# Tail phases of a graph network: eight PSUM banks in turn, and a chunk's one-hot load issued ahead of the store of the chunk two back

**Profiler page.** How to read it: one execution, slowest core, us unless ns; L and a number is a source line. 1 busy time by engine, 2 the same in 40 slices (tenths; PEclk the granted TensorE clock), 3 DMA queues, 4 the chain that set the end, 5 groups by cost and what they waited for, 6 DMA issues and landing times.

```text
span 17670.2 us, 484246 instructions
## 1 busy us (share of the span) xinstructions
PE 11587.6 (66%) x137166; PEld 9227.4 (52%) x137167; DVE 12564.8 (71%) x42970; ACT 9079.8 (51%) x30201; POOL 9152.5 (52%) x9997
## 2 busy tenths in 40 slices
PE   4976777777774534555554666777776666777775
PEld 3666666666664532333333665555554665555554
DVE  6777777777771116888887677777777667777777
ACT  0077777777772324555553333555554333555554
POOL 0077777777777775555552002555554002555554
PEclk9977777777776665555555887555555887555555
DMA  1000000000008974555553665444443666444444
GB/s 58 0 3 2 2 2 2 2 2 2 2 3 307 349 256 157 188 186 184 185 187 101 223 229 197 143 143 144 143 144 109 207 229 202 144 144 143 144 142 128
DMA packets 1087008, 2269.86 MB, mean 128 GB/s; under 512 B 281027, under 2 KB 683843, under 8 KB 961092
## 3 DMA queue, kind: packets, MB, share of 16 engines
q1 hardware_dynamic: 811716, 1842.86, 30.8%
q0 software_dynamic: 273536, 407.45, 9.3%
HBM read 1445.60 MB, written 804.09 MB: 127 GB/s over the span
## 4 chain that ended last, share of the span: by engine, by line
issue 23%; POOL 19%; PE 8%; DMA 5%; DVE 4%; SPq 1%; DVEq 1%; POOLq 0%; ACT 0%; ACTq 0%
POOL arena L714 12%; POOL arena L704 7%; PE bank L1771 5%; DMA arena<-tail_one_hots 5%; PE bank L1847 1%; DVE arena L1264 1%; PE bank L1813 1%; PE bank L1803 1%; DVE arena L1447 1%; PE bank L1887 0%; DVEq L1450 0%; DVE arena L1259 0%; SPq L565 0%; ACT arena L807 0%; DVE arena L1388 0%
## 5 line engine op out<-in xcount | busy, mean ns | idle before, releaser
L714 POOL DMA_INDIRECT arena<-tail_rows,idx_c x2904 | 2875.1, 990 | 3357.2 <-DVE idx_c L1291 2708.6
L678 POOL DMA_INDIRECT sorted_records<-arena x3232 | 3454.3, 1069 | 1861.3 <-DVE arena L1149 994.6
L1847 PE MATMUL bank<-arena 128*128 128x65 bf16 x34560 | 2384.1, 242 | 2079.4 <-POOL arena L704 1953.0
L1847 PEld LDWEIGHTS bank<-arena 128*128 128x128 bf16 x34560 | 1973.8, 129 | 3040.9 <-issue 1650.3
L704 POOL TENSOR_TENSOR arena<-arena 128x260 bf16<-128x260 f32 x2880 | 1811.5, 629 | 2855.4 <-DVE arena L1447 2815.1
L851 ACT ACTIVATE arena<-arena,expo 128x65 f32<-128x65 f32 x11520 | 3036.6, 334 | 11.7
L1771 PE MATMUL bank<-arena 128*128 x34560 | 2130.1, 233 | 1230.0 <-DMA arena<-tail_one_hots 504.0
L768 ACT ACTIVATE arena<-arena 128x98 bf16<-128x98 bf16 x9696 | 2775.5, 374 | 0.0
L1388 DVE CUSTOM_DVE_ANT_0 arena<-bank,arena 128x512 bf16<-128x512 f32 x2880 | 1983.6, 689 | 1109.7 <-PE bank L1813 766.6
L1771 PEld LDWEIGHTS bank<-arena 128*128 128x128 bf16 x34560 | 2026.0, 114 | 1334.5 <-issue 1302.9
L807 ACT COPY arena<-bank 128x256 f32<-128x256 f32 x2880 | 1077.8, 374 | 2280.8 <-PE bank L1771 2266.2
(11 more groups left out here) (271 smaller groups left out, 18520.0 us busy)
## 6 DMA issues: line engine op xcount, KB each, us to landing
tail_rows<-arena SPq DMA_DIRECT2D x360, 1056.0 KB
arena<-tail_one_hots SPq DMA_DIRECT2D x240, 1024.0 KB, 7.2
arena<-head_one_hots SPq DMA_DIRECT2D x240, 1024.0 KB, 6.5
arena<-edge_one_hots SPq DMA_DIRECT2D x960, 256.0 KB, 3.0
arena<-tail_lo_rows SPq DMA_DIRECT2D x120, 1024.0 KB
tail_one_hots<-arena SPq DMA_DIRECT2D x120, 1024.0 KB
arena<-head_lo_rows SPq DMA_DIRECT2D x120, 1024.0 KB
head_one_hots<-arena SPq DMA_DIRECT2D x120, 1024.0 KB, 9.4
```

The lines of the kernel that those rows point to most:

```text
L678: g.indirect_dma_start(out=rec_d, out_offset=bass.IndirectOffsetOnAxis(ap=dest8[k][:, s:s + 1], axis=0), in_=rec8[k][:, 4 * s:4 * s + 4], ...
L714: g.indirect_dma_start(out=gin[u * CH + n], out_offset=None, in_=rows_d, in_offset=bass.IndirectOffsetOnAxis(ap=idx_c[u % 2][:, n:n + 1], ...
L1847: ins = t.matmul(banks[5 + n % 2][:, 0:W0], edge_oh[n // 2][:, (n % 2 * R + r) * P:(n % 2 * R + r + 1) * P], cut, start=r == 0 and k == 0, ...
```

**Starting point.**

| | before |
|---|---|
| median of 3 executions | 17,693.07 us (17,686.61 to 17,699.57) |
| the profiled execution | 17,672.13 us, its span 17,670.2 us |
| TensorE matmul / weight load busy | 66% / 52% |
| VectorE busy | 71% |
| ScalarE busy | 51% |
| GpSimd busy | 52% |
| granted TensorE clock, mean | 0.653 of full speed |
| HBM traffic | 1,445.60 MB read, 804.09 MB written |
| tail phase 0 | about 5,394 to 6,510 us of the span |
| tail phases 1 and 2 | about 9,725 to 10,844 us and 13,730 to 14,854 us |

**Computes.**

```python
def agg(emb):
    a_input = jnp.concatenate([emb[head], emb[tail]], axis=-1)
    h = a_input @ fc_w.T + fc_b
    e = jnp.sum(h * rel_e, axis=-1)
    e = jnp.where(e > 0, e, LEAKY_SLOPE * e)
    m = jax.ops.segment_max(e, head, num_segments=N)
    ex = jnp.exp(e - m[head])
    denom = jax.ops.segment_sum(ex, head, num_segments=N)
    w = ex / denom[head]
    agg_emb = jax.ops.segment_sum(emb[tail] * w[:, None], head, num_segments=N)
    return agg_emb + emb

x = x + _L0_gnn_ref(relu(layernorm(x)), edge_weight, ...)   # one softmax-weighted sum of xn[col]
for _ in range(2):                                          # N_HOPS, on relu(layernorm(x))
    emb = agg(emb)
    emb = emb / jnp.maximum(norm(emb), EPS)
```

**Modification.** The banks are used eight in turn instead of four, and the waits of TensorE for a free bank go back eight groups instead of four. On SyncE chunk 0 is loaded ahead of the loop; in turn c the load of chunk c + 1 is issued and then the store of chunk c - 1, where it was the load of chunk c and then that store. The load waits for the same thing as before (the matmuls, in phase 0 the build, of the chunk two before the loaded one).

```diff
                 def load(c, i, u):
                     if p == 0:
-                        at_least(sp, t_built, c - 1)
+                        if not first(c, 2):
+                            sp.wait_ge(t_built, c - 1)
                         sp.dma_start(tail_raw[u], ...).then_inc(t_raw_in[u], 16)
                     else:
-                        sp.wait_ge(t_mm, QG * p + CH * (c - 1))
+                        if not first(c, 2):
+                            sp.wait_ge(t_mm, QG * p + CH * (c - 1))
                         sp.dma_start(tail_oh[p][u], toht_d[bass.ds(c * P, P), :]).then_inc(t_oh_in[u], 16)
...
                 def one(i):
                     for u in range(2):
                         c = 2 * i + u
-                        load(c, i, u)
+                        if not is_int(c, CHUNKS - 1):
+                            load(c + 1, i + u, 1 - u)
                         if not is_int(c, 0):
                             store(c - 1, 1 - u)
                 sp.wait_ge(t_begin, p + 1)
+                load(0, 0, 0)
                 rounds(sp, TAIL_ROUNDS, one)
...
                             a.copy(tail_out[p][u][...],
-                                   banks[n % 4][:, 0:R * width]...,
+                                   banks[n][:, 0:R * width]...,
                                    ).then_inc(t_evac, 1)
...
                         v.tensor_tensor(tail_sel[...],
-                                        banks[n % 4][:, 0:R * XW]...,
+                                        banks[n][:, 0:R * XW]...,
                                         toh[:, n * R:(n + 1) * R, :], ALU.mult).then_inc(t_sel, 1)
...
                         for n in range(CH):
                             grp = CH * c + n
-                            at_least(pe, t_evac, QG * p + grp - 3)
+                            at_least(pe, t_evac, QG * p + grp - 7 if not is_int(c, 0) else 0)
                             if p:
-                                at_least(pe, t_sel, QG * (p - 1) + grp - 3)
+                                at_least(pe, t_sel, QG * (p - 1) + grp - 7 if not is_int(c, 0) else 0)
                             for r in range(R):
                                 for k in range(3):
-                                    ins = t.matmul(banks[n % 4][...],
+                                    ins = t.matmul(banks[n][...],
```

More of the change, by code:

```diff
@@ L807, in one @@
                             a.copy(tail_out[p][u][:, n * RW:n * RW + R * W0].rearrange("p (r c) -> p r c", c=W0)[:, :, 0:D],
-                                   banks[n % 4][:, 0:R * width].rearrange("p (r c) -> p r c", c=width)[:, :, 0:D],
+                                   banks[n][:, 0:R * width].rearrange("p (r c) -> p r c", c=width)[:, :, 0:D],
                                    ).then_inc(t_evac, 1)
@@ L1259, in select @@
                         v.tensor_tensor(tail_sel[:, n * R * RELS:(n + 1) * R * RELS].rearrange("p (r t) -> p r t", t=RELS),
-                                        banks[n % 4][:, 0:R * XW].rearrange("p (r c) -> p r c", c=XW)[:, :, D:XW],
+                                        banks[n][:, 0:R * XW].rearrange("p (r c) -> p r c", c=XW)[:, :, D:XW],
                                         toh[:, n * R:(n + 1) * R, :], ALU.mult).then_inc(t_sel, 1)
@@ L1765, in one @@
                             grp = CH * c + n
-                            at_least(pe, t_evac, QG * p + grp - 3)
+                            at_least(pe, t_evac, QG * p + grp - 7 if not is_int(c, 0) else 0)
                             if p:
-                                at_least(pe, t_sel, QG * (p - 1) + grp - 3)
+                                at_least(pe, t_sel, QG * (p - 1) + grp - 7 if not is_int(c, 0) else 0)
                             for r in range(R):
                                 for k in range(3):
-                                    ins = t.matmul(banks[n % 4][:, r * width:(r + 1) * width],
+                                    ins = t.matmul(banks[n][:, r * width:(r + 1) * width],
                                                    tail_oh[p][u][:, (n * R + r) * P:(n * R + r + 1) * P],
```

**Outcome.** The kernel now needs 2.3% less time.

The changed kernel took 17,287.26 us (median of four executions, 17,261.22 to 17,296.77), beside 17,693.85 us (17,686.61 to 17,699.57) for the kernel before on the same chip. The ratio is 0.9771, 95% interval 0.9756 to 0.9785: 407 us less. The profiled execution took 17,296.21 us.

A forecast was written before the change was run, and what follows sets the result against it. VectorE was to become the bound of tail phases 1 and 2, DMA engines just under it: 240 x (9.26 - 7.0) = 542 us saved, nothing from phase 0, giving 17,150 us, range 17,070 to 17,380 us.

The forecast's parts named there:

- the buffer is free when the matmuls end, and only SyncE's program order makes the load late: Tail phases 1 and 2: load c stands behind the store of c-2; reordering removes TensorE's 4.07 us wait every second chunk.
- 7.0 us a chunk, since VectorE becomes the bound at 6.57 us: Tail phases 1 and 2: chunk falls from 9.26 to 7.0 us, VectorE's 6.57 plus 0.4 us, saving 542 us.
- the matmuls at 5.5 us: Tail phases 1 and 2: TensorE's matmuls take about 5.5 us a chunk, below VectorE's 6.57 us.
- The 0.4 us added for late landings: Tail phases 1 and 2: 0.4 us a chunk added because store and load would nearly fill each chunk.
- load and store in one queue delay each other, near 8 us a chunk: Tail phases 1 and 2: chunk stays near 8 us, 17,390 us in all; called more likely than the clock loss, no chance given.
- a wait for a bank: Tail phases 1 and 2: TensorE waits 0.87 us a chunk for banks VectorE reads; eight banks let it run ahead.
- VectorE works 6.57 us a chunk: Tail phases 1 and 2: VectorE's busy time, 709 us over 108 chunks, taken as what each chunk needs.
- phase 0 is bound by the DMA engines, so nothing is gained there: Tail phase 0: DMA share 1.00 at 349 GB/s, so earlier issue only lengthens the queue; no saving counted.
- denser matmuls bring the granted clock down to 0.50: Tail phases: TensorE's clock falls from 0.86, 96 matmuls take about 9.5 us, 17,740 us in all; called unlikely, no chance given.

**Why the prediction was right, and where it was off.**

**The main cause.** The kernel got faster because the load of a chunk's one-hots is no longer issued behind the store of the chunk two back, which waits for VectorE's reduction. Before, the load was issued 4.1 us after its buffer had come free, and TensorE stood still for 4.07 us before every second chunk until it landed (219.7 us in a stretch of 1,000 us, 2.03 us a chunk); after, the load is issued 0.2 us after its buffer comes free, and this wait is absent. Of the 1.7 us that a chunk got shorter, 0.9 us came off TensorE's gaps altogether (2.90 to 1.97 us a chunk, as TensorE's read of tile numbers, which half of the time lay hidden in the wait, now shows in full) and 0.8 us off its matmuls, which ran more of the time at the higher clock. With the new order alone and four banks the kernel took 17,317.75 us where the kernel before took 17,653.20 us (ratio 0.9808, interval 0.9791 to 0.9824), and with the eight banks alone 17,658.88 us (1.0003, 0.9994 to 1.0013). The whole change gave 0.9771 (0.9756 to 0.9785). The order is the cause; the banks add a little on top of it, 0.25 us a chunk (7.85 to 7.60 us; the two intervals lie just apart), and nothing without it.

**The step "the buffer is free when the matmuls end, and only SyncE's program order makes the load late".** Right. A load also lands sooner, 4.9 us after its issue where it was 7.2 us; it used to be issued 0.6 to 1.0 us behind a store of 1,056 KB, and now stands some 3 us ahead of one.

**The term "7.0 us a chunk, since VectorE becomes the bound at 6.57 us".** This is the term that was off, in size and in what it names as the bound: the chunk takes 7.60 us, and 240 chunks give 400 us, not 542 us. The time of 17,287 us lies in the range of 17,070 to 17,380 us but 137 us above the point. VectorE isn't the bound: cutting its reduction from 1.82 to 0.99 us shortened the chunk by 0.10 us at most. TensorE is: its matmuls (5.59 us a chunk) and its gaps (1.97 us) add up to the whole chunk of 7.57 us. I had priced the matmuls at 5.5 us, which was right, and the gaps at nothing. The 0.4 us added for late landings paid for something that didn't come either: no wait for the one-hots is left. That the time still lies in the range is in part luck: the range reached up to a chunk of 8 us for loads that land late, and what filled it was TensorE's register read, which the prediction didn't have.

**The rival "load and store in one queue delay each other, near 8 us a chunk".** It didn't come. The chunk of 7.60 us is not far from it, but the loads landed sooner than before, and TensorE waited for none.

**What the gaps are.** At the head of a chunk TensorE reads eight tile numbers from SBUF into registers, and no matmul behind the read starts before it has ended. The trace has the read as an instruction of its own, of 1.93 us or more, that starts 0.2 to 0.5 us before the last matmul of a chunk ends; the next matmul starts 0.3 to 0.5 us after it. With the numbers read once a phase the chunk takes 6.25 us; with one of the eight numbers of every chunk used, 7.43 us, and gaps of 1.4 and 2.4 us between the chunks; with all eight, 7.60 us. With the reads of two chunks together the gap between these two chunks went, and the two reads (3.89 and 2.41 us) made one gap of 6.56 us ahead of both: it is the read itself that holds TensorE up. In the kernel before, half of the reads lay hidden in the 4.07 us wait for the load (one ran for the first 2.2 of 4.08 us), and the other half stood in the view of the waits as a wait for VectorE, at 0.87 us a chunk. I took that for a wait for a bank and expected eight banks to end it. It barely changed (93.0 us in 1,000 us before, 93.6 us in the 767 us of the phase that were looked at after), because it had mostly not been a wait for a bank: 1.41 us of it stood between chunks, and only 0.32 us in the middle of one. With the eight banks alone the 0.32 us went and the 1.41 us stayed. A wait that a view puts down to an engine that had long finished its work should be compared with what the waiting engine itself does there. The Trainium skill, "DMA: Bandwidth & Descriptors", section "Latency and other measured facts", gives a `tensor_load` a floor of about 600 ns, without saying what it reads. The trace calls the read here TENSOR_LOAD, and it took 1.93 us at the least, so the floor alone would have been too low a price; the runs decide.

**The step "VectorE works 6.57 us a chunk".** Somewhat too high as a floor: where its eight selections never waited they took 3.29 us together, 0.41 us each, where one alone takes 0.49 us, and the chunk came down to 6.25 us (with the queue of loads and stores full at 343 GB/s as well, so the floor may be lower still). Busy time measured in a stretch full of waits isn't a floor.

**The step "phase 0 is bound by the DMA engines, so nothing is gained there".** Right in the sum and wrong in the reason. From its first to its last store phase 0 took 1,064.1 us where it took 1,102.8 us, at 364 GB/s where it had 349 GB/s, so a DMA share of 1.00 wasn't a ceiling. The order alone gave that (1,060.2 us, with the banks alone 1,100.0 us), and with the tile numbers read once a phase it took 1,017.4 us: TensorE's register read held up phase 0 too. But the work after it waits for a gather of the sorted records that GpSimd issues at its own pace beside phase 0: VectorE's wait for it grew from 187.2 to 223.1 us and took up 35.9 of the 38.7 us.

**The rival "denser matmuls bring the granted clock down to 0.50".** It went the other way, from 0.86 to 0.95 in the same 200 us of phase 1. The clock's levels are 1.2 and 2.4 GHz, so a mean of 0.95 says that TensorE was at the lower one for about a tenth of the time, and for more than a quarter before. The matmuls of a chunk fell from 6.38 us (687.6 us over 107.8 chunks) to 5.59 us, so 0.79 of the 1.7 us saved a chunk came off the matmuls themselves and only the rest off the gaps. Right after the 4.08 us gap before the change ScalarE's copies, one for 12 matmuls, followed each other at 1.14 us, later in the same chunk at 0.61 us; at the slow pace throughout a chunk would take 9.1 us, near the 9.5 us at which the rival priced it. The prediction had priced the matmuls at the full clock, about 5.5 us, without asking what they took before. That the shorter waits are what keeps the clock up is read from the traces, not tried by itself: 96 matmuls took 6.82 us after the gap of 4.08 us before the change, and 5.26 us after one of 1.73 us in the changed kernel; after gaps of about 2.3 us it was 6.80 us in the changed kernel and 5.25 us in the one that uses only the first number. The Trainium skill, "TensorE: Matmul & The Clock Gate", Part 1, says that the gate is at half rate when the array has been idle and at full rate when it has been busy. By that rule the clock rises here, and the trace agrees with 0.86 to 0.95.

**What to carry to other kernels.**

When one queue issues both prefetches and write-backs, look at what each issue stands behind: a load whose buffer is long free is late if a store in front of it waits for another engine. Before a new bound is named, add up busy time and every gap of each engine over one turn of the loop, the gaps at its head too; a wait of the same length at the head of every turn, whichever engine it is put down to, may be the waiting engine's own register read. An instruction that is left in a kernel to learn its price has to be found in the trace: here a read whose result nobody used was gone. And a gain in a stage counts only if what comes next was waiting for that stage, not for another one that runs beside it.

**What the runs showed of the hardware that was not expected.**

- A read of eight numbers from SBUF into TensorE's registers took 1.93 us or more, and no matmul behind it started before it had ended. It left TensorE idle for 1.4 to 2.5 us at the head of every chunk.
- Moving the reads of two chunks together took the gap in the middle away and made that at the head of the turn 6.56 us instead of 2.27 us; the first of the two reads took 3.89 us. In the same kernel head phase 0, whose code was not touched, grew from 2,718 to 2,864 us between its first and last matmul of the sums, with 264 packets of the instruction queue q8 between 6,600 and 9,700 us where there were 13. A change of a few instructions in one loop came with a loss in another. Whether the packets cost the time is open: head phase 1 of the changed kernel, with 304 packets of q8 from 10,500 to 13,650 us, took 2,676 us between the same two matmuls, no more than head phase 0 with 13. Whether the place of the code does it wasn't tried.
- At 6.25 us a chunk ScalarE waited for the landing of the row store two chunks back, 333.7 us in the 617 us of the phase that were looked at, and the queue of loads and stores moved 343 GB/s at a share of 100.7%: the DMA engines are as near to being the bound as VectorE.
